# Attention scores as f32 products in four row groups, with Q and K copied straight from PSUM

### What is the reference?

```python
# cross attention (per image; pe is a position table)
q, k, v = query + pe, key + pe, value + pe
scores = einsum('bhqd,bhkd->bhqk', heads(q @ Wq.T), heads(k @ Wk.T)) / sqrt(16)
ctx = einsum('bhqk,bhkd->bhqd', softmax(scores, -1), heads(v @ Wv.T))
x = layer_norm(ctx @ Wo.T + q)
x = layer_norm(relu(x @ W1.T + b1) @ W2.T + b2 + x)
# then layer_norm again, self attention (with biases on q, k, v and the output) and layer_norm, then the experts
```

### What was edited?

Q and K hold 4 slots of four 32-row groups: a head's 16 features stand at the start of a group, and the score products are plain f32 over 16 rows (17 with the maxima). The weights of K and Q are spread at load time, with zero columns between heads, so each needs twice as many projection products, and ScalarE copies the product (with bias, in the second attention) from PSUM to where the scores read it; `stage`, the stacks and the low parts are gone. The maxima go to Q in one DMA per half. The bias products of K, Q and W1 give way to biases in ScalarE's copies. The tail of an attention is issued after rounds 1 and 2 of the next one, its output product after round 4; the second attention's V products move after round 5 of its own pass; several filler products go or shrink.

```diff
-W_PROJ, W_K, W_V, W_Q, W_O, W_1, W_2, W_QB, W_KB, W_VB, W_OB = range(11)
+W_PROJ, W_K, W_K2, W_V, W_Q, W_Q2, W_O, W_1, W_2, W_KB, W_KB2, W_QB, W_QB2, W_VB, W_OB = range(15)
+SLOTS, GROUP = 4, 32
...
-QK_ROWS = 3 * HD
-QKM_ROWS = QK_ROWS + 2
+QK_ROWS = HD
+QKM_ROWS = QK_ROWS + 1
...
 AT_PE = {
-    "own": {0: 5.25, 1: 9.75, 2: 12.85, 3: 14.1, 4: 16.2},
-    "tail": {0: 0, 2: 0},
-    "middle": {0: 0, 2: 0.5, 3: 0.75, 6: 1.5, 8: 4.75, 9: 6.25, 11: 8.75, 12: 9.75, 16: 16.7, 18: 16.7, 19: 16.95, 21: 16.95, 22: 16.95, 24: 16.95, 25: 16.95},
-    "last": {0: 0, 2: 0.25, 3: 2.25, 6: 7.25, 8: 14.7},
-    "first": {0: 2.5, 2: 3, 3: 4.25, 4: 5.75, 5: 6, 6: 8.25, 7: 10.75, 10: 15.45, 12: 16.95, 13: 16.95},
+    "own": {0: 5.25, 1: 9.75, 2: 12.85, 3: 14.1, 4: 16, 5: 5.5},
+    "tail": {0: 1, 2: 2},
+    "middle": {0: 4, 2: 4.25, 3: 4.5, 6: 6, 8: 6.5, 9: 6.75, 11: 8, 12: 8.25, 16: 15.6, 18: 16.2, 19: 16.3, 21: 16.4, 22: 16.5},
+    "last": {0: 4, 2: 4.25, 3: 4.5, 6: 8, 8: 12.7},
+    "first": {0: 5.3, 2: 5.6, 3: 6.5, 4: 6.8, 5: 7.5, 6: 8.5, 7: 9.8, 10: 15.6, 12: 16.5, 13: 16.6},
...
-FILL_TAIL = ((3, 2), (2, 3))
-FILL_START = ((1, 3), (0, 3))
-FILL_FIRST = ((5, 3), (3, 5))
-FILL_SECOND = {1: 1, 2: 1, 3: 3}
+FILL_TAIL, FILL_AO = 2, 2
+FILL_SECOND = ({1: 1, 2: 1, 3: 3}, {3: 3})
...
-        Q, K = both("Q", [P, HC, S], F32R), both("K", [P, HC, S], F32R)
-        stage = both("stage", [P, 2, C, 2, S], F32R)
+        Q, K = both("Q", [P, SLOTS, S]), both("K", [P, SLOTS, S])
...
+        def group(g, n):
+            return slice(GROUP * g, GROUP * g + n)
...
-                for m, ready in enumerate((mx_hi, mx_lo)):
-                    sp.wait_ge(ready[l].s, ready[l].at(i, 2 * a + h))
-                    for c in range(C):
-                        r = 64 * c + QK_ROWS + m
-                        sp.dma_start(Q[l][r:r + 1, h * HB:(h + 1) * HB, :].bitcast(F32),
-                                     mrow[c * HB:(c + 1) * HB, h, m, :].bitcast(F32)).then_inc(max_r[h][l].s, 16)
+                sp.wait_ge(mx_hi[l].s, mx_hi[l].at(i, 2 * a + h))
+                sp.dma_start(Q[l][QK_ROWS:P:GROUP, h * 2:h * 2 + 2, :], mrow[:, h, :]).then_inc(max_r[h][l].s, 16)
...
+            def heads(l, w, bank, done):
+                for m in range(2):
+                    last = by_feature(l, w, bank, m)
+                last.then_inc(done[l].s, 1)
...
-                        part_ = slice(64 * c, 64 * c + rows)
-                        s = 2 * jj + e
+                        part_ = group(2 * (jj % 2) + c, rows)
+                        s = 2 * (jj // 2) + e
...
             def attention(i, l, a, beside):
                 beside(0)
-                pe.wait_ge(ex.s, ex.at(i, max(number(l, a) - 2, -1)))
-                warm(pW[0], 1)
-                fill(pW[0], FILL_START[l][a])
-                for c in range(C):
-                    pe.wait_ge(k_r[c][l].s, k_r[c][l].at(i, a))
-                    pe.wait_ge(q_r[c][l].s, q_r[c][l].at(i, a))
                 for r in range(ROUNDS):
                     n = number(l, a) + r
+                    if r % (ROUNDS // HALVES) == 0:
+                        h = r // (ROUNDS // HALVES)
+                        pe.wait_ge(kh_ok[l].s, kh_ok[l].at(i, 2 * a + h))
+                        pe.wait_ge(qh_ok[l].s, qh_ok[l].at(i, 2 * a + h))
...
                 elif n == 18:
-                    bias(2, pD[l])
                     pe.wait_ge(hi_x4[l].s, hi_x4[l].at(i, 0))
-                    by_feature(l, W_KB, pD[l], 0, False)
+                    heads(l, W_KB, pD[l], mm_k)
                 elif n == 19:
-                    by_feature(l, W_KB, pD[l], 1, False).then_inc(mm_k[l].s, 1)
+                    heads(l, W_KB2, pT[l], mm_k)
                 elif n == 21:
-                    bias(1, pT[l])
-                    by_feature(l, W_QB, pT[l], 0, False)
+                    pe.wait_ge(kh_ok[l].s, kh_ok[l].at(i, 2))
+                    heads(l, W_QB, pD[l], mm_q)
...
+            def half_of(tile, l, h):
+                return tile[l][:, 2 * h:2 * h + 2, :].rearrange("p a b -> p (a b)")
+
+            def heads_biased(tile, l, h, bank, col, done):
+                for m in range(2):
+                    last = act.activation(tile[l][:, 2 * h + m, :], bank[:, m * S:(m + 1) * S], ACT.Identity,
+                                          bias=hb[:, col + 2 * h + m:col + 2 * h + m + 1])
+                last.then_inc(done[l].s, 1)
```

More of the change, by code:

```diff
@@ L31 @@
 HC = H // C
+HBIAS = 11
 G, EPG = 4, 2
@@ L94, in build @@
                  "pos": sbd("pos", [P, T, D]), "rows": sbd("rows", [P, 11, D]), "brow": sbd("brow", [P, 12]),
-                 "bfeat": sbd("bfeat", [2 * C, 3, P]), "chunk_r": sbd("chunk_r", [2 * C, C * S], F32R),
-                 "part": sbd("part", [2 * C, 2]),
+                 "hb": sbd("hb", [P, HBIAS]),
                  "wr": sbd("wr", [P, C, 12])}
@@ L196, in gate_stage @@
         c8 = [sb(f"c8_{i}", [B, 1]) for i in range(3)]
+        raw = sb("raw", [P, len(SPREAD), C, D])
         hid = sb("hid", [R, B])
@@ L204, in gate_stage @@
         w_in, small_in, w_hi, w_lo, mask0, masks = sems("w_in small_in w_hi w_lo mask0 masks")
-        dw_in, ahead_in, chunk_in = sems("dw_in ahead_in chunk_in")
-        chunk = ctx.enter_context(nc.sbuf_tensor("g_chunk", [2 * C, C * S], F32))
+        dw_in, ahead_in, dw_zero, hb_zero, spread_ok = sems("dw_in ahead_in dw_zero hb_zero spread_ok")
+        raw_in = [sem(f"g_raw_in{j}") for j in range(len(SPREAD))]
         lane = lambda n: [sem(f"g_{n}{l}") for l in range(2)]
@@ L235, in _ @@
             sp.dma_start(gw["w1"][:, :, :], I["g_w1"].rearrange("(c p) n -> p c n", p=P)).then_inc(small_in, 16)
-            for n in ORDER:
+            for j, (_, at) in enumerate(SPREAD):
+                sp.dma_start(raw[:, j, :, :], I["wall"][at].rearrange("(c p) n -> p c n", p=P)).then_inc(raw_in[j], 16)
+            for n, at in WALL.items():
                 if n not in (W_O, W_OB):
-                    sp.dma_start(dw[:, n, :, :], I["wall"][n].rearrange("(c p) n -> p c n", p=P)).then_inc(dw_in, 16)
+                    sp.dma_start(dw[:, n, :, :], I["wall"][at].rearrange("(c p) n -> p c n", p=P)).then_inc(dw_in, 16)
                     continue
@@ L253, in _ @@
                          ).then_inc(ahead_in, 16)
-            sp.dma_start(ahead["bfeat"][:, :, :], I["bfeat"]).then_inc(ahead_in, 16)
-            sp.dma_start(chunk[:, :], I["chunk"]).then_inc(chunk_in, 16)
-            sp.dma_start(ahead["part"][:, :], I["part"]).then_inc(ahead_in, 16)
+            sp.wait_ge(hb_zero, 1)
+            for x_, col in ((2, 1), (1, 5)):
+                for q in range(2):
+                    for c in range(C):
+                        r0 = GROUP * (2 * q + c)
+                        for h in range(2):
+                            sp.dma_start(ahead["hb"][r0:r0 + HD, col + 2 * h:col + 2 * h + 2],
+                                         I["bfeat"][c, x_, :].rearrange("(k h q e) -> h q k e", h=2, q=2, e=2)[h, q]
+                                         ).then_inc(ahead_in, 16)
+            for m in range(C):
+                sp.dma_start(ahead["hb"][:, 9 + m:10 + m], I["bfeat"][m, 0, :].rearrange("(p o) -> p o", o=1)
+                             ).then_inc(ahead_in, 16)
             sp.dma_start(ahead["brow"][:, :], I["br"].partition_broadcast(P)).then_inc(ahead_in, 16)
             sp.dma_start(ahead["wr"][:, :, :], I["wr"].rearrange("(c p) n -> p c n", p=P)).then_inc(ahead_in, 16)
-            sp.wait_ge(ahead_in, 16 * 10)
+            sp.wait_ge(ahead_in, 16 * 26)
+            sp.wait_ge(spread_ok, 4 * len(SPREAD))
             sp.wait_ge(dw_in, 16 * DW_LOADS)
@@ L287, in _ @@
                                    pattern=[[CH4, B]], channel_multiplier=-1).then_inc(masks, 1)
+            pool.memset(ahead["hb"][:, :], 0.0).then_inc(hb_zero, 1)
+            last = None
+            for n, _ in SPREAD:
+                last = pool.memset(dw[:, n:n + 2, :, :], 0.0)
+            last.then_inc(dw_zero, 1)
+            pool.wait_ge(dw_zero, 1)
+            for j, (n, _) in enumerate(SPREAD):
+                pool.wait_ge(raw_in[j], 16)
+                for ic in range(C):
+                    for c in range(C):
+                        heads = dw[:, n:n + 2, ic, :].rearrange("p h (e q c k) -> p h e q c k", e=2, q=2, c=C)
+                        pool.tensor_copy(heads[:, :, :, :, c, 0:HD].rearrange("p h e q k -> p h e q k"),
+                                         raw[:, j, ic, c * P:(c + 1) * P].rearrange("p (k h q e) -> p h e q k", h=2, q=2, e=2)
+                                         ).then_inc(spread_ok, 1)
             pool.wait_ge(var_ok, 1)
@@ L563 @@
 AT_PE = {
-    "own": {0: 5.25, 1: 9.75, 2: 12.85, 3: 14.1, 4: 16.2},
-    "tail": {0: 0, 2: 0},
-    "middle": {0: 0, 2: 0.5, 3: 0.75, 6: 1.5, 8: 4.75, 9: 6.25, 11: 8.75, 12: 9.75, 16: 16.7, 18: 16.7, 19: 16.95, 21: 16.95, 22: 16.95, 24: 16.95, 25: 16.95},
-    "last": {0: 0, 2: 0.25, 3: 2.25, 6: 7.25, 8: 14.7},
```

(193 more changed lines are left out.)

112 lines of the change are left out of this document (34 added, 78 removed).

### What does the profiler show before the change?

The page is one execution under the profiler, slowest core; times in us unless marked ns, Lnnn a source line. Parts: engine busy times, 40 slices in busy tenths (PEclk is TensorE's granted clock), DMA queues, the critical chain, the costliest instruction groups (busy, mean ns, idle before and its releaser), DMA issues. The chain is left out here.

```text
span 822.5 us, 13385 instructions
## 1 busy us (share of the span) xinstructions
PE 690.9 (84%) x4702; PEld 492.1 (60%) x4702; DVE 481.8 (59%) x1261; ACT 282.8 (34%) x467; POOL 183.3 (22%) x205
## 2 busy tenths in 40 slices
PE   5862469998999999899998999999899797699990
PEld 4750356565666656566665656666565555598870
DVE  2996335738366473846738465563846634577774
ACT  2110114233242423325243241524324041476661
POOL 0000531111220111122011220201211000467754
PEclk9995659999999999999999999999999978799996
DMA  2390842251522325042240605233040503622200
GB/s 90 103 322 11 290 69 60 60 95 36 90 53 52 72 48 109 23 90 53 53 98 22 129 2 90 54 66 65 2 90 2 91 15 128 214 64 93 95 25 10
DMA packets 56775, 64.50 MB, mean 78 GB/s; under 512 B 7390, under 2 KB 50115, under 8 KB 56456
## 3 DMA queue, kind: packets, MB, share of 16 engines
q1 hardware_dynamic: 43256, 44.92, 22.8%
q10 hardware_dynamic: 10512, 10.62, 5.8%
q0 software_dynamic: 2944, 8.13, 3.1%
HBM read 29.56 MB, written 9.31 MB: 47 GB/s over the span
## 5 line engine op out<-in xcount | busy, mean ns | idle before, releaser
L1362 DVE TENSOR_REDUCE a_nmax<-wide 128x4 f32<-128x1024 f32 x128 | 150.4, 1213 | 42.6 <-PE wide L982 41.9
L856 POOL TENSOR_TENSOR a_rstd<-a_var,nhalf 128x2 f32<-128x2 f32 x40 | 27.9, 696 | 468.4 <-DVE a_var L1327 468.4
L1213 ACT ACTIVATE a_E<-wide 128x1024 f32<-128x1024 f32 x128 | 124.4, 1019 | 22.8 <-PE wide L982 22.3
L1186 ACT ACTIVATE a_th<-bank 128x512 f32<-128x512 f32 x48 | 28.6, 597 | 197.8 <-PE bank L921 197.8
L133 PE MATMUL bank<-a_th,dw 128*128 128x256 f32 x320 | 86.7, 408 | 3.7 <-ACT a_th L1186 3.5
L133 PE MATMUL bank<-dw,a_th 128*128 128x256 f32 x320 | 82.2, 388 | 0.0
L982 PE MATMUL wide<-a_K,a_Q 48*128 48x256 f32 x512 | 63.9, 333 | 18.1 <-DVE a_nmax L1362 8.5
L133 PEld LDWEIGHTS bank<-a_th,dw 128*128 128x128 f32 x320 | 58.4, 196 | 22.9 <-ACT a_th L1186 9.7
L133 PEld LDWEIGHTS bank<-dw,a_th 128*128 128x128 f32 x320 | 57.2, 190 | 22.0 <-ACT a_th L1186 10.5
L982 PE MATMUL wide<-a_Q,a_K 50*128 50x256 f32 x512 | 61.0, 328 | 11.1 <-ACT a_E L1213 7.7
L971 PE MATMUL bank<-a_E,a_va 128*32 128x256 f32 x1024 | 69.4, 389 | 0.9 <-ACT a_E L1213 0.9
(11 more groups left out here) (274 smaller groups left out, 1146.5 us busy)
## 6 DMA issues: line engine op xcount, KB each, us to landing
a_K<-a_stage SPq DMA_DIRECT2D x64, 128.0 KB, 3.6
a_Q<-a_stage SPq DMA_DIRECT2D x64, 128.0 KB, 4.7
w<-in_w_dram SPq DMA_DIRECT2D x1, 4096.0 KB
a_K<-a_stage ACTq DMA_DIRECT2D x32, 128.0 KB, 3.0
a_Q<-a_stage ACTq DMA_DIRECT2D x32, 128.0 KB, 4.4
xc_d<-a_x SPq DMA_DIRECT2D x16, 256.0 KB, 4.2
m_w<-in_w_dram SPq DMA_DIRECT2D x8, 512.0 KB, 7.3
dw<-in_wall_dram SPq DMA_DIRECT2D x9, 256.0 KB, 4.6
```

The costliest lines, as they stand in the source:

```text
L856: pool.tensor_tensor(rstd[l][:, :], var[l][:, :], nhalf[:, 0:T], ALU.pow).then_inc(rs_ok[l].s, 1)
L1186: act.activation(halves(dst[l]), pT[l][:, :], ACT.Copy).then_inc(done[l].s, 1)
L1213: act.activation(Ex[g % 2][:, kt, :, :], pW[r % 2][:, :].rearrange("p (h s) -> p h s", h=4), ACT.Exp, scale=HD ** -0.5).then_inc(ex.s, 1)
L1362: dve.tensor_reduce(nmax[l][:, t, :].rearrange("p (h c q e) -> p h q c e", h=HALVES, c=C, q=2)[:, jj // 2, jj % 2, :, :], pW[r % 2][:, :]. ...
```

### How fast was the old version?

| | |
|---|---|
| median of 3 runs | 824.65 us (824.42 to 826.97) |
| profiled execution, its own time | 824.36 us |
| its span in the trace | 822.5 us |
| TensorE matmul (PE) busy | 690.9 us, 84% |
| TensorE weight load (PEld) busy | 492.1 us, 60% |
| VectorE (DVE) busy | 481.8 us, 59% |
| ScalarE (ACT) busy | 282.8 us, 34% |
| GpSimd (POOL) busy | 183.3 us, 22% |

### What was expected?

It took the serial chain between passes as the bound: 4 to 5 us a pass from the gap, against 2 us more TensorE work, put at net 2 us, 30 us in sixteen passes; 796 us, range 758 to 838.

### What happened to the run time?

Run time went up by 25.2%.

| | before | after |
|---|---|---|
| median | 825.72 us (824.42 to 826.97, 4 runs) | 1038.49 us (1023.31 to 1039.88, 4 runs) |
| span of the profiled execution | 822.5 us | 1038.1 us |
| PE busy | 690.9 us | 937.7 us |
| DVE busy | 481.8 us | 446.4 us |
| mean granted TensorE clock | 0.942 | 0.847 |

The change makes the kernel slower by a quarter: ratio 1.2516, 95% interval 1.238 to 1.2651.

The account below looks back on a forecast made before the run.

Parts of the forecast that it names:

- closing the seam between two passes: Between a pass's last exponential and the next score round: three or four rounds come out of the gap, 4 to 5 us a pass.
- The way there: At the start of a pass: round 0 starts after four products and two copies, about 4.5 us after turned x4, not 14.5.
- The step that failed: TensorE's score rounds: four f32 products, two at a time, estimated at 0.7 us against 0.50; 3 us more in 16 rounds.
- The doubled products of K and Q: K and Q projections on TensorE: 8 more products at about 0.24 us each, 1.9 us more a pass.
- The fillers and bias products that go: TensorE work removed in each pass: bias products and fills that go return about 3 us.
- the sum: Per pass: 2 us of added TensorE work against part of the gap taken back; net gain put at 2 us.
- The strongest way to the other side: Score rounds: f32 products in two row groups do not overlap, TensorE becomes the limit, about 850 us; slower overall given 0.28.
- the case without overlap: Score rounds whose f32 products in two row groups do not overlap: 0.95 us a round on TensorE, 7 us more a pass.

### Why was the prediction wrong?

The main cause of the measured outcome: plain f32 score products over 16 or 17 rows load TensorE until the other engines wait for it, by their work and by the clock. In the kernel before, nothing but the scores' type changed to f32 costs 117 us (943.78); in the changed kernel, nothing but the scores stored as fp32r takes 184 us off (854.65); and nothing but 32 rows instead of 16 or 17 takes 111.5 us off (926.97), with the clock back at full.

- The forecast was that closing the seam between two passes saves 4 to 5 us a pass. That the seam would shorten, and by about so much, was right. Where K and Q are both made, the time from the last exponential to the next score round fell from 12.7 to 8.6 us, and to 3.6 to 6.7 with the added score and projection work taken back; that kernel took 806.53 us, 20 us under the kernel before. The way there was put too short: the next round was to start 4.5 us after the turned x4 is copied, behind four products, instead of 14.5. It started 11.0 us after (385.09 to 396.12), and 8.1 us after in the kernel with 32 rows, at full clock (354.27 to 362.33), because the code issues all 16 products of K and Q ahead of it. And a shorter seam is a gain only while TensorE has time to spare: in the changed kernel VectorE's maxima idle 195.6 us for its scores and ScalarE's exponentials 196.1 us, where it was 41.9 and 22.3 before.
- The step that failed: a score round in f32 was put at 0.7 us of TensorE, 3 us more in a pass. It is 1.06 us at full clock, start of a round to start of what follows it (0.43 before, 311.91 to 312.34 in the rows below), and about 2.0 at half. The size came from a timeline row of eight f32 instructions in 1.99 us, read as eight products of 0.24. An f32 product is two instructions, and the row held four products of 0.50. The counts said so in advance: the code makes 44 products of this kind for each of the 8 images, 352, and the trace of before lists 704 instructions (groups of 320, 320 and 64). The score products, in fp32r, were listed as 512 + 512 for 1024, so these were single. Hence the round grows by 0.63 us: 256 rounds make 161 us, not 48. The rows of the kernel before (timeline, then part 5 of its page):

```profile
311.91 0.50 PE L982 MATMUL wide<-a_Q,a_K 50*128 50x256 f32 x4 [0.41 <-ACT a_E L1213]
312.34 1.07 PE L971 MATMUL bank<-a_E,a_va 128*32 128x256 f32 x16
...
364.78 0.74 PE L982 MATMUL wide<-a_K,a_Q 48*128 48x256 f32 x8
...
L133 PE MATMUL bank<-a_th,dw 128*128 128x256 f32 x320 | 86.7, 408 | 3.7 <-ACT a_th L1186 3.5
L133 PE MATMUL bank<-dw,a_th 128*128 128x256 f32 x320 | 82.2, 388 | 0.0
L982 PE MATMUL wide<-a_K,a_Q 48*128 48x256 f32 x512 | 63.9, 333 | 18.1 <-DVE a_nmax L1362 8.5
...
L982 PE MATMUL wide<-a_Q,a_K 50*128 50x256 f32 x512 | 61.0, 328 | 11.1 <-ACT a_E L1213 7.7
```

- The Trainium skill, page "FP8 and Floating Point Precision", section TensorE Precision Notes, says that true f32 takes four passes through the array. The traces fit this, if an fp32r product is taken as one pass: two f32 rounds in a row, 16 instructions for 8 products, took 2.00 us; less the 0.40 us of a single instruction, that is 0.107 us for each further one, or 0.21 us a product. Eight fp32r products in a row took 0.74 us; less 0.33 us, that is 0.058 us a product. The ratio is about 3.6.
- The doubled products of K and Q were put at 1.9 us a pass by the same misreading. The eight products of K or of Q took 3.72 us at full clock, the four of before 1.99, so it is 3.5 us for both; halving them again took 60 us off the changed kernel.
- The fillers and bias products that go were put at 3 us a pass. The fillers fell from 95.1 to 48.1 us of busy time in the stage and the bias products from 11.8 to 0, together 3.7 us a pass: about right, and too little to matter.
- The clock was in no term of the sum. It was 1.00 in the window read before, and it was taken to stay. In the second halves, the rounds before the exponentials, it fell to 0.50, in one stretch with TensorE busy 16.00 of 16 us; the kernel that held it at 1.00 by score products over 32 rows took 926.97 us instead of 1038.49, so the fall cost 111.5 us.
- The strongest way to the other side was named as TensorE becoming the limit, at 850 us, if products of two row groups do not overlap. The other engines did come to wait for TensorE, but not for that reason: the two groups did overlap (a round's four products, eight instructions, took 1.13 us, where four f32 products over all 128 rows take 1.99). Even overlapped, the round was dearer than the price given to the case without overlap.

The account: of the 213 us, 111.5 are clock. The other 101 are what is left of the work at full clock: by the rows 161 us more for the scores and 55 for K and Q (16 passes of 3.5), less the 59 us of fillers and bias products that went (16 passes of 3.7), make 157. The remaining 56 us must have gone into the shorter seam and into time in which TensorE had stood idle; that is what the sum leaves over, and the two were not told apart.

### What carries over to other kernels?

Before costing a matmul from a row, count: products in the code against instructions on the page; where the page has twice as many, the row's mean is of half a product, and a change of type changes the count. A reordering that fills a gap pays only as long as the engine that must fill it is not the one being loaded: price the load first, in units of the whole span. And when an edit lets matmuls use fewer rows, look at the granted clock of each half of a pass, not at its mean over the span. Here the remedy was free: products over all 32 rows of a group, the added rows adding nothing to the sums, cost the same at full clock (138.2 us in the first halves with 16 rows and with 32) and took 111.5 us off, which left the kernel still 100 us above the one before; added filler products also raised the clock, but cost 55 us net.

### What did the runs show of the hardware that was not expected?

The granted clock of kernels with the same count of f32 score products differed with the rows that these address: with 16 or 17 rows a group, long stretches of the second halves ran at 0.50, in the one shown with PE busy in every microsecond; with 32 rows, the added ones adding nothing to the sums, the stage ran at 1.00; with 48 rows in two larger groups, at 0.99. A score round took 2.08 us in such a stretch and 1.13 us in the other two kernels. With one-pass (fp32r) scores over 16 and 17 rows the clock also fell in part, to 0.89 from 130 to 715 us. The first halves of the changed kernel kept full clock with 16 rows: their score products cost 138.2 us, as with 32. How few rows are too few, and beside what other work, was not tried.
